# Relu feed-forward's last norm moved to VectorE, with Fourier's statistics made there, and Fourier written out in four groups

### What does this kernel compute?

```python
# end of _L2_xattn_ref: x here is the sublayer's own value
ff = jax.nn.relu(x @ lin1_w.T + lin1_b) @ lin2_w.T + lin2_b
return _ln(x + ff, ln3_g, ln3_b)          # norm, scale, offset

# _L2_ffn_ref
x_freq = jnp.fft.fft(x, axis=-1)
y_freq = jnp.einsum('bnd,do->bno', x_freq, w)
y = jnp.real(jnp.fft.ifft(y_freq, axis=-1))
return y + bias

x = x + _L2_xattn_ref(_layernorm(x, axis=-1), ctx_1024, ...)
x = x + _L2_ffn_ref(_layernorm(x, axis=-1), ...)
x = x + _L3_xattn_ref(_layernorm(x, axis=-1), ctx_1024, ...)
```

### Which lines change?

In the Relu feed-forward VectorE makes the scale, the offset and the join of each group, and then the statistics of the joined stream; GpSimd only makes reciprocal deviations, two for each group, the second being Fourier's. They are kept in `k.ahead["fo"]`. Fourier has no statistics and no GpSimd part any more, and its hardware loop is replaced by four groups of four tiles written out: VectorE makes all normalises, then all bias additions, then the four final additions; TensorE makes all transposes, then all products; ScalarE makes the four copies, then both clears of the stacks.

```diff
+    k.ahead["fo"] = {n: k.sb(f"fo_{n}", s, F32, k.rest) for n, s in (("two", [P, NT, 2]), ("rstd", [P, NT]))}
...
 def stage_fourier(k):
...
-    nc, w, S = k.nc, k.w, 4
-    TURNS = B // S
+    nc, w, T = k.nc, k.w, 4
+    GROUPS = NT // T
+    two, rstd = (k.ahead["fo"][n] for n in ("two", "rstd"))
...
             @block.vector
             def _(v):
-                with v.Fori(0, TURNS) as i:
-                    order = Order(k, v, "dve", i, TURNS, 2 * S)
-                    for s in range(S):
-                        ln_stats(k, order, k.x[:, bass.ds((i * S + s) * T2, T2), :], six[s], two[s], lambda ins: ins.then_inc(stats, 1))
...
+                order = Order(k, v, "dve")
+                for j in range(GROUPS):
+                    normalise(nc, xn, k.x, two, rstd, range(j * T, (j + 1) * T)).then_inc(xn_r, 1)
+                v.wait_ge(xn_r, GROUPS)
+                for j in range(GROUPS):
+                    order.mark(nc.vector.tensor_tensor(k.x[:, group(j), :], k.x[:, group(j), :], w["L2_bias"][:].unsqueeze(1).to_broadcast([P, T, P]), ALU.add))
+                order.settle()
+                for j in range(GROUPS):
+                    v.wait_ge(out_ps, j + 1)
+                    nc.vector.tensor_tensor(k.x[:, group(j), :], k.x[:, group(j), :], k.bank[4 + j][:].rearrange("p (t d) -> p t d", t=T), ALU.add)
+                order.close()
...
             def _(act):
+                for j in range(GROUPS):
+                    act.wait_ge(turn_ps, j + 1)
+                    nc.scalar.copy(flat(xnT[:, group(j), :]), k.bank[j][:]).then_inc(turn_r, 1)
                 clear(k, act, "L3", 0, 0)
-                with act.Fori(0, TURNS) as i:
-                    for s in range(S):
-                        act.wait_ge(pe_r, i * S * 2 + s + 1)
-                        nc.scalar.copy(xnT[s][:], k.bank[2 * s][:, 0:L]).then_inc(ev, 1)
                 clear(k, act, "L3", 1, 0)
...
+                for j in range(GROUPS):
+                    pe.wait_ge(xn_r, j + 1)
+                    for t in range(T):
+                        ins = nc.tensor.transpose(k.bank[j][:, t * P:(t + 1) * P], xn[:, j * T + t, :], w["ident"][:])
+                    ins.then_inc(turn_ps, 1)
+                for j in range(GROUPS):
+                    pe.wait_ge(turn_r, j + 1)
+                    for t in range(T):
+                        ins = nc.tensor.matmul(k.bank[4 + j][:, t * P:(t + 1) * P], xnT[:, j * T + t, :], w["fourier"][:], start=True, stop=True)
+                    ins.then_inc(out_ps, 1)
...
-        stats, rs, n0 = k.norms(GROUPS)
-        t_r, yT_ps, yT_r, h_ps, h_r, o_ps, out_r, joined, again = (k.sem("rf_" + n) for n in (
-            "t", "yT_ps", "yT", "h_ps", "h", "out_ps", "out", "joined", "renormed"))
+        stats, rs, n0 = k.norms(2 * GROUPS)
+        f_six, f_two, f_rstd = sb("f_six", [P, NT, 6]), k.ahead["fo"]["two"], k.ahead["fo"]["rstd"]
+        t_r, yT_ps, yT_r, h_ps, h_r, o_ps, out_r = (k.sem("rf_" + n) for n in ("t", "yT_ps", "yT", "h_ps", "h", "out_ps", "out"))
         with nc.Block() as block:
             @block.gpsimd
             def _(pool):
@@ -1831,17 +1814,27 @@
                     order.settle()
                     nc.gpsimd.tensor_tensor(t[:, g, :], t[:, g, :], vec(5).unsqueeze(1).to_broadcast([P, T, P]), ALU.add).then_inc(t_r, 1)
                 for j, g in enumerate(groups):
-                    pool.wait_ge(stats, n0 + j + 1)
+                    pool.wait_ge(stats, n0 + 2 * j + 1)
                     rstd_on_pool(k, order, two[:, g, 1], rstd[:, g], T).then_inc(rs, 1)
-                    pool.wait_ge(again, j + 1)
-                    order.mark(gain(nc.gpsimd, order, out[:, g, :], vec(6), vec(7), t[:, g, :]))
-                    order.settle()
-                    nc.gpsimd.tensor_tensor(k.x[:, g, :], k.x[:, g, :], t[:, g, :], ALU.add).then_inc(joined, 1)
+                    pool.wait_ge(stats, n0 + 2 * j + 2)
+                    rstd_on_pool(k, order, f_two[:, g, 1], f_rstd[:, g], T).then_inc(rs, 1)
                 order.close()
 
             @block.vector
             def _(v):
                 order = Order(k, v, "dve")
+
+                def finished(j):
+                    g = groups[j]
+                    v.wait_ge(rs, n0 + 2 * j + 1)
+                    order.mark(normalise(nc, out, t, two, rstd, range(g.start, g.stop)))
+                    order.settle()
+                    order.mark(gain(nc.vector, order, out[:, g, :], vec(6), vec(7), t[:, g, :]))
+                    order.settle()
+                    order.mark(nc.vector.tensor_tensor(k.x[:, g, :], k.x[:, g, :], t[:, g, :], ALU.add))
+                    order.settle()
+                    ln_stats(k, order, k.x[:, g, :], f_six[:, g, :], f_two[:, g, :], lambda ins: ins.then_inc(stats, 1))
+
                 for j, g in enumerate(groups):
                     v.wait_ge(t_r, j + 1)
                     v.wait_ge(o_ps, j + 1)
@@ -1849,8 +1842,7 @@
                     order.settle()
                     v.sem_inc(out_r, 1)
                     ln_stats(k, order, t[:, g, :], six[:, g, :], two[:, g, :], lambda ins: ins.then_inc(stats, 1))
-                    v.wait_ge(rs, n0 + j + 1)
-                    normalise(nc, out, t, two, rstd, range(g.start, g.stop)).then_inc(again, 1)
+                    finished(j)
                 order.close()
 
             @block.scalar
```

More of the change, by code:

```diff
@@ L841, in stage_fourier @@
     with ExitStack() as local:
-        sb = lambda n, s, d=F32: [k.sb(f"fo_{n}{j}", s, d, local) for j in range(S)]
-        six, two, rstd, xn, xnT = sb("six", [P, T2, 6]), sb("two", [P, T2, 2]), sb("rstd", [P, T2]), sb("xn", [P, T2, P]), sb("xnT", [P, L])
+        xn, xnT = k.sb("fo_xn", [P, NT, P], F32, local), k.sb("fo_xnT", [P, NT, P], F32, local)
         sem = lambda n: k.sem("fo_" + n)
-        stats, rs, n0 = k.norms(B)
-        xn_r, pe_r, ev, done = (sem(n) for n in ("xn", "pe", "evac", "done"))
+        xn_r, turn_ps, turn_r, out_ps = (sem(n) for n in ("xn", "turn_ps", "turn", "out_ps"))
@@ L847, in stage_fourier @@
+        group = lambda j: slice(j * T, (j + 1) * T)
         with nc.Block() as block:
[L848 to L851, removed]
-                    for s in range(S):
-                        pool.wait_ge(stats, n0 + i * S + s + 1)
-                        rstd_on_pool(k, order, two[s][:, :, 1], rstd[s][:], T2).then_inc(rs, 1)
-                    order.close()
             @block.vector
@@ L858, in _ @@
             def _(v):
-                with v.Fori(0, TURNS) as i:
-                    order = Order(k, v, "dve", i, TURNS, 2 * S)
-                    for s in range(S):
-                        ln_stats(k, order, k.x[:, bass.ds((i * S + s) * T2, T2), :], six[s], two[s], lambda ins: ins.then_inc(stats, 1))
[L863 to L872, removed]
-                        order.settle()
-                        v.wait_ge(pe_r, i * S * 2 + S + s + 1)
-                        nc.vector.tensor_tensor(xs, xs, k.bank[2 * s + 1][:, 0:L].rearrange("p (t d) -> p t d", t=T2), ALU.add).then_inc(done, 1)
-                    order.close()
```

### What did one profiled run look like?

The page is one execution under the profiler, slowest core; times in us unless marked ns, Lnnn a source line. Parts: engine busy times, 40 slices in busy tenths (PEclk is TensorE's granted clock), DMA queues, the critical chain, the costliest instruction groups (busy, mean ns, idle before and its releaser), DMA issues. The chain is left out here.

```text
span 1359.6 us, 20345 instructions
## 1 busy us (share of the span) xinstructions
PE 1096.9 (81%) x6665; PEld 809.7 (60%) x6668; DVE 1001.7 (74%) x2651; ACT 651.0 (48%) x1446; POOL 672.4 (49%) x819
## 2 busy tenths in 40 slices
PE   3954679999999789999856777556888777999997
PEld 3741356767677667888644444434555365788886
DVE  4567757676767489999865773376788479999987
ACT  1425565666666253444253543224565554444443
POOL 1113146787877496666523324622111087566664
PEclk9985599999999988999967998868999968999999
DMA  6510000000000111111115410016551021101112
GB/s 209 157 37 1 1 1 1 1 2 1 1 1 1 46 49 47 47 47 47 39 57 168 145 43 1 1 61 144 128 128 29 3 64 61 47 32 40 42 36 63
DMA packets 51119, 68.95 MB, mean 51 GB/s; under 512 B 9107, under 2 KB 33504, under 8 KB 50199
## 3 DMA queue, kind: packets, MB, share of 16 engines
q1 hardware_dynamic: 49671, 67.36, 17.6%
q10 hardware_dynamic: 1344, 0.30, 0.1%
HBM read 53.17 MB, written 14.17 MB: 50 GB/s over the span
## 5 line engine op out<-in xcount | busy, mean ns | idle before, releaser
L1468 POOL CAST e_h_high<-e_h 128x512 fp32r<-128x512 f32 x288 | 257.3, 923 | 136.9 <-ACT e_h L1642 134.0
L1534 DVE TENSOR_TENSOR e_h_low<-e_h,e_h_high 128x512 fp32r<-128x512 f32 x288 | 253.8, 938 | 22.2 <-POOL e_h_high L1468 14.7
L1642 ACT ACTIVATE e_h<-bank,w_L_b 128x512 f32<-128x512 f32 x160 | 108.6, 690 | 117.6 <-PE bank L1666 117.5
L2317 ACT ACTIVATE L_prob<-bank 128x512 f32<-128x512 f32 x192 | 111.0, 601 | 83.8 <-PE bank L2451 67.0
L2229 DVE TENSOR_REDUCE L_nmax<-bank 128x2 f32<-128x512 f32 x192 | 125.0, 680 | 31.3 <-PE bank L2435 31.2
L1221 ACT ACTIVATE ca_prob<-ca_sm,ca_mx 128x128 f32<-128x128 f32 (+1 forms) x256 | 113.7, 446 | 55.6 <-DVE ca_mx L1124 32.6
L1642 ACT ACTIVATE e_h<-bank 128x512 f32<-128x512 f32 x128 | 76.4, 599 | 101.6 <-PE bank L1666 94.3
L1664 PE MATMUL bank<-e_x_high,e_first_high 128*128 128x512 f32 x288 | 117.1, 407 | 3.0 <-ACT e_h L1642 3.0
L1060 POOL TENSOR_SCALAR ca_prob<-ca_prob,ca_rden 128x256 f32<-128x256 f32 x128 | 118.7, 927 | 0.0
L1059 POOL TENSOR_SCALAR ca_prob<-ca_prob,ca_rden 128x128 f32<-128x128 f32 x128 | 77.7, 607 | 81.2 <-DVE ca_rden L1134 81.2
L1665 PE MATMUL bank<-e_x_low,e_first_high 128*128 128x512 f32 x288 | 116.1, 403 | 0.0
(11 more groups left out here) (392 smaller groups left out, 2447.1 us busy)
## 6 DMA issues: line engine op xcount, KB each, us to landing
e_gate_row<-e_gate_rows SPq DMA_DIRECT2D x64, 256.0 KB, 3.2
L_rows_of_pairs<-L_parts SPq DMA_DIRECT2D x96, 128.0 KB, 1.9
L_qs<-L_rows_of_pairs SPq DMA_DIRECT2D x16, 384.0 KB, 5.0
L_ks<-L_rows_of_pairs SPq DMA_DIRECT2D x16, 384.0 KB, 6.8
e_raw<-in_L_W SPq DMA_DIRECT2D x20, 256.0 KB, 3.0
e_raw<-in_L_up_w SPq DMA_DIRECT2D x8, 256.0 KB, 4.0
e_raw<-in_L_down_w SPq DMA_DIRECT2D x8, 256.0 KB, 4.6
L_ctxT<-in_ctxT SPq DMA_DIRECT2D x2, 768.0 KB, 5.0
```

The costliest lines, as they stand in the source:

```text
L1468: nc.gpsimd.tensor_copy(h_high[n % 2][:, c, :], h[n % 2][:, c, :]).then_inc(high_r, 1)
L1534: nc.vector.tensor_tensor(h_low[n % 2][:, c, :], h[n % 2][:, c, :], as_f32(h_high[n % 2][:, c, :]), ALU.subtract).then_inc(low_r, 1)
L1642: nc.scalar.activation(h[n % 2][:, c, :], k.bank[UPS[(4 * n + c) % NU]][:], act_fn, bias=w["L3_b1"][:, u:u + 1] if bias else 0.0).then_inc ...
```

### How long did it take before?

| | before |
|---|---|
| median of 3 runs | 1361.53 us |
| the profiled execution: its time / its span | 1361.39 / 1359.6 us |
| PE busy, share of the span | 1096.9 us, 81% |
| DVE busy, share of the span | 1001.7 us, 74% |
| POOL busy, share of the span | 672.4 us, 49% |
| 845 to 870 us (Relu feed-forward): PE, DVE, POOL busy; granted clock | 22.65, 9.15, 14.35 us; 1.00 |
| 870 to 880 us (its end, to Fourier): PE, DVE, POOL busy; granted clock | 0.00, 3.08, 5.74 us; 0.61 |
| 880 to 900 us (Fourier): PE, DVE, POOL busy; granted clock | 11.62, 15.36, 7.05 us; 0.60 |
| DVE's wait for PE before its four additions in Relu (line 1848) | 11.86, 3.84, 3.83, 3.40 us |

### What happened to the run time?

The kernel needs nearly the same time, 0.48% less.

The kernel took 1355.78 us after the change (median of 6 runs, 1354.49 to 1358.13) against 1361.88 us before (6 runs beside them, 1359.01 to 1362.97): 6.1 us less. The ratio on record is 0.9952, with a 95% interval of 0.9935 to 0.9969 (the two medians alone divide to 0.9955). The profiled execution after took 1354.49 us, with a span of 1352.7 us.

A forecast was written before the change was run, and what follows sets the result against it. Nothing overlaps the join of Relu and Fourier, so each stage's last engine sets the kernel's end, ScalarE's clears bounding Fourier too. 1361.5 + 2.0 (Relu) - 6.5 (Fourier) gives about 1357.0 us, range 1355.0 to 1359.8.

The forecast's parts named there:

- Fourier, the forecast held: Fourier stage: written out and without statistics, it would shrink by 6.5 us, from 20.2 us to 13.7.
- the clears would end the stage: Fourier, ScalarE: last copy ends near 6.4 us, then both clears of 3.60 us follow, to 13.7.
- the products: Fourier, TensorE: sixteen products take 7.1 us, from eight in 3.61, so VectorE's last addition ends at 13.6.
- a faster TensorE clock would gain nothing: Fourier: ScalarE's copies and clears bound the stage too, to 13.7 us, so a faster TensorE clock gains nothing.
- The mis-sized term in Relu: Relu feed-forward: the stage would grow by 2.0 us, 1.3 in its tail and about 0.7 in the groups ahead.
- The slip of 0.7 us: Relu, groups ahead: about 3.9 us of new VectorE work overfills waits for TensorE of 3.8, 3.8 and 3.40 us.
- The tail behind that addition: Relu's end: VectorE's three passes, statistics and rstd for Fourier end at 880.06 against 878.76, 1.3 us later.
- the price of a pass with its settle: Relu, VectorE: a 128x512 addition takes 0.69 us, about 0.83 with the settle, so three passes take 2.5 us.
- the statistics in the groups ahead: Relu, VectorE: statistics take 1.4 us of the about 3.9 us of new work to fit into the wait for TensorE.
- The rival on the slower side: Relu: VectorE's passes take GpSimd's 1.26 us, relu ends about 8.9 us later, 1363.9 us; slower by over 0.2%: chance 0.04.

### Why was the prediction right, and where its terms were off?

The prediction gave 1357.0 us (1355.0 to 1359.8), 4.5 us less than before: Relu 2.0 us longer, Fourier 6.5 us shorter. The kernel took 1355.78 us, 6.1 us less. From Relu's first output addition (VectorE's first addition of a second product to the residual) to the start of attention the trace has 55.50 us before and 48.85 after, 6.65 less. Relu and Fourier both came out shorter than forecast, so their errors added up.

**The main cause.** In these stages Relu's end, the clearing of semaphores, Fourier and the start of attention follow each other with nothing beside them, so all work taken out of that chain comes off the kernel's time. Put back one after the other, its parts give: Fourier written out, with its statistics and Relu as before, 52.53 us for the stretch, 2.97 us of the gain; then, with scale, offset and join on VectorE in place of GpSimd, 51.06 us, another 1.47; then, with the statistics made in Relu, 48.85 us, another 2.21. The other way round, Relu's part alone, with Fourier still in its loop, gave 51.20 us and 4.30 of the 6.65. Medians of the whole kernel were 1360.09, 1358.03 and 1357.74 us for the first, the second and this last kernel, against 1362.56 before in the same set; their intervals overlap, so the split rests on the traces.

**Fourier, the forecast held and was a little short.** 20.2 us to its last engine's end were to become 13.7; they became 12.99 (883.14 to 896.13). The 0.7 us lie in ScalarE's part: the first clear began (889.02) 5.88 us after the stage's start, where the last copy had been put to end near 6.4, and the two clears took 7.11 us. That the clears would end the stage was right: with one clear put ahead of the copies the stage took 10.06 us from VectorE's start to attention's, against 13.35 after the change, and the kernel took 1350.64 us. So the change itself gave some of its gain away by putting both clears behind the copies. This also hides part of what writing out is worth: with Fourier written out and its statistics kept in it, attention waited 3.69 us after VectorE's last addition, against 0.37 us before the change. About 3.3 us, by that difference, is an estimate of what the clears cost there; no run took it away in that kernel.

**The mis-sized term in Fourier: the products.** Sixteen were priced at 7.1 us by the eight of a turn before, which took 3.61 us. They took 3.80 us, and VectorE's last addition ended 9.68 us after the start, not 13.6. The forecast had ScalarE end the stage by only 0.1 us (13.7 against 13.6). It was luck that this price, 3.3 us too high, stood beside a longer term and did not enter the sum. The profile's windows after the change (columns: stretch, length, busy time and count of PE, PEld, DVE, ACT, POOL, then granted clock, DMA share and GB/s):

```profile
884.30:886.00 1.70, 1.69 (x7) 1.38 (x8) 1.70 (x8) 0.54 (x1) 0.00 (x0) 0.50 0.01 5
886.00:888.30 2.30, 2.30 (x12) 1.67 (x10) 2.27 (x8) 1.22 (x3) 0.00 (x0) 0.50 0.00 0
888.30:890.00 1.70, 1.70 (x16) 1.70 (x16) 1.67 (x4) 1.46 (x2) 0.00 (x0) 0.97 0.00 0
890.00:892.20 2.20, 2.10 (x19) 1.90 (x18) 1.94 (x4) 2.20 (x1) 0.00 (x0) 1.00 0.00 0
```

and the windows of the same work before, the products of its two turns:

```profile
885.80:889.50 3.70, 3.65 (x18) 3.40 (x16) 2.27 (x6) 0.37 (x1) 0.00 (x0) 0.53 0.00 0
...
896.00:899.70 3.70, 3.64 (x18) 3.35 (x16) 2.27 (x6) 3.43 (x2) 0.00 (x0) 0.53 0.00 0
```

Before, both turns' products ran almost wholly at 1.2 GHz (0.53). After, TensorE transposes all sixteen tiles with hardly a gap, at 0.50, and the products that follow run at 0.97 to 1.00, that is 2.4 GHz. The Trainium skill, "TensorE: Matmul & The Clock Gate", section "What's actually happening", says that the default is the gated clock and that activity releases it; the rows after the change agree (0.50, then 1.00), while rows of another kernel, in the last section, show the clock falling again with TensorE at work. The forecast said that a faster TensorE clock would gain nothing, and it gained hardly anything: with the join on VectorE and the statistics in Fourier the products took 4.56 us, and attention still waited 2.90 us after VectorE's last addition, for ScalarE. Still, with Relu as before and the same Fourier the clock rose during the last transposes (0.71 from 895.0 to 895.5 us), the sixteen transposes took 4.00 us instead of 4.20, the clears began earlier, and Fourier took 17.85 us instead of 18.03.

**The mis-sized term in Relu.** It was to grow by 2.0 us and grew, to GpSimd's last reciprocal deviation, by 0.84 (33.70 to 34.54 us), and the time from there to Fourier's start fell from 1.21 to 0.96. Two readings were off. The slip of 0.7 us before the last group did not come: its addition starts 25.05 us after the first, against 25.03 before, for the new work took 3.42 us (869.27 to 872.69), not 3.9. The tail behind that addition was to grow by 1.3 us and grew by 0.82 (8.67 to 9.49). Most of both errors is the price of a pass with its settle (VectorE's wait on a semaphore for its own instruction before): 0.83 us was read from the output addition, but the passes follow each other every 0.72 to 0.73 us (869.30, 870.02, 870.75). Three passes took 2.18 us (869.30 to 871.48) instead of 2.5, which is 0.32 of some 0.48 us in each. The rest is mainly the statistics in the groups ahead (1.21 us for 1.4) and, in the tail, the settle before the passes (0.03 us for 0.14). The code has an extra semaphore increment between the output addition and its statistics, which may be what made 0.83; no run took it away alone.

**The rival on the slower side** was VectorE at GpSimd's pace, 1.26 us a pass and 1363.9 us in all. The passes took 0.69 us each. The Trainium skill, "Trainium Architecture — The Big Picture", section "The five engines, in one table", puts streaming elementwise work on GpSimd at twice VectorE's time; here it is 1.26 to 0.69, a ratio of 1.8.

### What carries over to other kernels?

Between two stages that follow each other without overlap, take the work of the later one that only needs finished tiles and put it where an engine of the earlier one waits; measure that wait group by group, for here 3.42 us of work just fitted into 3.40. Then look for what ends the later stage: side work such as a clear belongs in a wait that its engine has anyway, here ahead of ScalarE's first copy, and that order alone was worth 3.29 us of the stage. It has to fit there: with Fourier's loop kept and its statistics gone, the same clear ahead of the copies made TensorE wait 0.85 us for them. Price a chain of passes from passes that follow each other directly, and compare variants by a stretch between two fixed instructions.

### What did the runs show that was not expected?

The clock rose and fell again within Fourier, with little idle time. With the statistics gone and Fourier still in its loop, the clock rose as the first turn's products ended (0.50 from 888.0 to 888.5 us, 0.97 from 888.5 to 889.0). TensorE was then idle for only 1.38 us; the second turn's transposes had a granted clock of 1.00, and its products 0.53. The fall came just after these products had begun (0.94 from 891.5 to 892.0, 0.50 from 892.0 to 892.5). From the windows of that kernel (columns: stretch, length, busy time and count of PE, PEld, DVE, ACT, POOL, then granted clock, DMA share and GB/s):

```profile
884.70:888.60 3.90, 3.78 (x16) 3.49 (x16) 2.27 (x6) 0.86 (x4) 0.00 (x0) 0.51 0.00 0
889.90:891.80 1.90, 1.54 (x8) 0.83 (x9) 1.90 (x7) 1.04 (x3) 0.00 (x0) 1.00 0.00 0
891.80:895.40 3.60, 3.58 (x18) 3.29 (x16) 2.32 (x7) 3.43 (x3) 0.00 (x0) 0.53 0.00 0
```

So the faster clock came to the short transposes and was gone for the longer products; no run shows why it fell there. Also, the start of the stretch lay anywhere from 845.06 to 852.68 us in the profiled executions, with the stages ahead of it left as they were; why is not shown. That is more than the whole gain, while the stretch itself, from Relu's first output addition to attention's start, came within 0.8 us of what was worked out ahead for each experiment by adding up the work in the chain.
